# Head turns and group statistics of an attention layer moved from TensorE to VectorE in a four-layer image kernel

**Profiler page.** How to read it: one execution, slowest core, us unless ns; L and a number is a source line. 1 busy time by engine, 2 the same in 40 slices (tenths; PEclk the granted TensorE clock), 3 DMA queues, 4 the chain that set the end, 5 groups by cost and what they waited for, 6 DMA issues and landing times.

```text
span 152.3 us, 3718 instructions
## 1 busy us (share of the span) xinstructions
PE 146.1 (96%) x1405; PEld 114.5 (75%) x1405; DVE 104.0 (68%) x265; ACT 109.1 (72%) x261; POOL 51.7 (34%) x115
## 2 busy tenths in 40 slices
PE   7989999999999999999999999999999999999992
PEld 4679989877778679767766668767677657799991
DVE  0569999999996797648996279549876213255643
ACT  3589889764779756984688854796278896768870
POOL 6566984673344411622231031350200000725100
PEclk9999999999999999999999999999999999999999
DMA  5960000000000000000000000000000010000013
GB/s 148 336 273 4 9 0 0 0 2 4 2 2 4 0 2 6 0 0 2 6 4 4 4 0 0 9 0 4 4 0 4 8 40 0 34 4 34 0 37 136
DMA packets 2800, 4.30 MB, mean 28 GB/s; under 512 B 352, under 2 KB 2272, under 8 KB 2784
## 3 DMA queue, kind: packets, MB, share of 16 engines
q1 hardware_dynamic: 2496, 3.87, 7.3%
q10 hardware_dynamic: 288, 0.21, 0.4%
HBM read 2.90 MB, written 1.05 MB: 26 GB/s over the span
## 4 chain that ended last, share of the span: by engine, by line
PE 87%; DMA 4%; DVE 2%; ACT 2%; SPq 1%; issue 1%; POOL 1%; DVEq 0%
PE psum L647 11%; PE psum L658 10%; PE psum L626 9%; PE psum L553 5%; PE psum L573 5%; DMA tab<-in_weights 4%; PE psum L602 3%; PE psum L699 3%; PE psum L544 3%; PE psum L518 2%; PE psum L685 2%; PE psum L728 2%; PE psum L535 2%; PE psum L563 2%; PE psum L669 2%; PE psum L720 2%
## 5 line engine op out<-in xcount | busy, mean ns | idle before, releaser
L1148 DVE TENSOR_REDUCE nmax<-psum 128x4 f32<-128x1024 f32 x32 | 38.1, 1215 | 8.9 <-PE psum L626 8.8
L907 ACT ACTIVATE pT<-psum 128x1024 f32<-128x1024 f32 x32 | 31.4, 1026 | 3.6 <-PE psum L647 3.5
L647 PE MATMUL psum<-qk 32*128 32x256 f32 (+1 forms) x256 | 18.3, 400 | 0.1
L626 PE MATMUL psum<-qk 16*128 16x256 f32 (+1 forms) x256 | 18.1, 396 | 0.3 <-issue 0.3
L658 PE MATMUL psum<-pT,vaug_all 128*32 128x256 f32 x256 | 15.7, 382 | 0.0
L383 POOL TENSOR_SCALAR mv<-mv 128x1 f32<-128x1 f32 x16 | 6.2, 386 | 27.2 <-DVE mv L1088 27.0
L327 POOL TENSOR_TENSOR rstd<-vare,half 128x1 f32<-128x1 f32 x16 | 10.8, 678 | 12.3 <-DVE vare L1101 12.3
L626 PEld LDWEIGHTS psum<-qk 16*128 16x128 f32 (+1 forms) x256 | 11.8, 184 | 4.2 <-ACT pT L907 1.0
L647 PEld LDWEIGHTS psum<-qk 32*128 32x128 f32 (+1 forms) x256 | 11.6, 184 | 4.4 <-issue 1.5
L333 POOL COPY zE<-zE 128x17 f32<-128x17 f32 x8 | 1.6, 200 | 38.4 <-ACT zE L924 38.4
L658 PEld LDWEIGHTS psum<-pT,vaug_all 128*32 128x32 f32 x256 | 7.4, 109 | 6.2 <-issue 1.7
(11 more groups left out here) (160 smaller groups left out, 353.9 us busy)
## 6 DMA issues: line engine op xcount, KB each, us to landing
out<-x SPq DMA_DIRECT2D x8, 128.0 KB, 1.9
...
qk<-stage_all SPq DMA_DIRECT2D x16, 8.0 KB
...
```

Of the source, the lines that this page charges most:

```text
L626: last = mm(bank[(b0, b1)[j // 2] + j % 2][:, u * TOK:(u + 1) * TOK], at[:, u, 0, :], at[:, :, 1, :], start=True, stop=True)
L647: last = mm(bank[(b0, b1)[j // 2] + j % 2][:, m * TOK:(m + 1) * TOK], at[:, m, 1, :], at[:, :, 0, :], start=True, stop=True)
L907: go(pT[g](i)[:, 2 * k:2 * k + 2].rearrange("p j m t -> p j (m t)"), pair(home["st", g, i][k]), ACT.Exp).then_inc(s["exp" + "EO"[g]], 1)
L1148: v.tensor_reduce(nmax2(i)[:, g, 2 * k:2 * k + 2, :], pair(home["sm", g, i][k]).rearrange("p j (u m) -> p j u m", u=TILES), AX.X, ALU.max, ...
```

**Old kernel.**

| | us |
|---|---|
| median of 3 runs | 154.07 |
| lowest and highest run | 153.34 and 155.71 |
| profiled execution, its own time | 154.05 |
| profiled execution, span of the trace | 152.3 |
| TensorE busy | 146.1 (96%) |
| ScalarE busy | 109.1 (72%) |
| VectorE busy | 104.0 (68%) |
| GpSimd busy | 51.7 (34%) |

**Computes.**

```python
# group norm (L1: g = 32 groups of 4 channels, L2: g = 16 groups of 8)
xg = x.reshape(B, H, W, g, C // g)
mean = jnp.mean(xg, axis=(1, 2, 4), keepdims=True)
var = jnp.var(xg, axis=(1, 2, 4), keepdims=True)
xn = ((xg - mean) * jax.lax.rsqrt(var + EPS)).reshape(B, H, W, C) * scale + bias
# L2, n = 8 heads, hd = 16
qkv = jnp.einsum('bhwc,cd->bhwd', xn, w_qkv)
qkv = qkv.reshape(B, H * W, n, 3 * hd).transpose(0, 2, 3, 1).reshape(B * n, 3 * hd, H * W)
q, k, v = jnp.split(qkv, 3, axis=1)
scores = jax.nn.softmax(jnp.einsum('bcq,bck->bqk', q, k) * hd ** (-0.5), axis=-1)
o = jnp.einsum('bqk,bck->bqc', scores, v)
o = o.reshape(B, n, H * W, hd).transpose(0, 2, 1, 3).reshape(B, H, W, C)
out = jnp.einsum('bhwc,cd->bhwd', o, w_out) + b_out + skip
```

**Change tried.** The heads of L2 keep their natural order in the values and in the output weights. Both `pv` products of an image go to the two halves of one PSUM bank. VectorE transposes that bank in blocks of 32 x 32 to SBUF (`turned`); there a partition holds a position, and the sums of weights stand beside the values. VectorE divides, and transposes the quotient back in 32 x 32 blocks (`back`), which gives the 128 channels on partitions again. `ot`, `ont` and ScalarE's copies `oc` and `onc` go; ScalarE copies only the turned input (`x2c`), 256 columns for 512, straight to the tile to which the projection is added.

For the group norms VectorE joins the per-channel statistics of 2, 4 and (L2) 8 neighbouring partitions by shuffles within 32 partitions, and one aggregate over all of them gives mean and variance of the group; the averaging matmuls, the mean square on GpSimd and the variance step go, and their two 128-column matrices are not loaded. All engines have new lists of steps; of them only a few lines of VectorE's stand here.

```diff
-    (("mean1", P), ("w1_q", C), ("w1_k", C), ("w1_v", C), ("w1_qT", C), ("w1_kT", C), ("w1_vT", C), ("w1_o", C),
+    (("w1_q", C), ("w1_k", C), ("w1_v", C), ("w1_qT", C), ("w1_kT", C), ("w1_vT", C), ("w1_o", C),
      ("gamma_wide", C)),
-    (("mean2", P), ("w2_q", C), ("w2_k", C), ("w2_v", C), ("w2_o", C)),
+    (("w2_q", C), ("w2_k", C), ("w2_v", C), ("w2_o", C)),
...
-    order = [SETS * j + g for g in range(SETS) for j in range(QUADS)]
     at("w2_q")[:] = heads[:, :, 0].reshape(C, C)
     at("w2_k")[:] = heads[:, :, 1].reshape(C, C)
-    at("w2_v")[:] = heads[:, order, 2].reshape(C, C)
-    at("w2_o")[:] = t["L2_conv_w_out"].reshape(HEADS, HD, C)[order].reshape(C, C)
+    at("w2_v")[:] = heads[:, :, 2].reshape(C, C)
+    at("w2_o")[:] = t["L2_conv_w_out"]
...
-        bn = [ring(f"bn{k}", [P, 6]) for k in (1, 2)]
-        mv = [ring(f"mv{k}", [P, 2]) for k in (1, 2)]
-        nvar, vare, rstd = ([ring(f"{n}{k}", [P, 1]) for k in (1, 2)]
-                                      for n in ("nvar", "vare", "rstd"))
+        bn = [ring(f"bn{k}", [P, 6 * GROUPS_OF[k - 1]]) for k in (1, 2)]
+        mv, vare, rstd = ([ring(f"{n}{k}", [P, w]) for k in (1, 2)] for n, w in (("mv", 2), ("vare", 1), ("rstd", 1)))
...
-        oT = [ring(f"oT{g}", [P, TOK]) for g in range(SETS)]
-        oinv = ring("oinv", [P, TILES, HEADS])
-        on = ring("on", [P, TILES, HEADS, HD])
-
-        onT = ring("onT", [P, 2 * TOK])
+        BLOCKS = TOK // 32
+        oB = ring("oB", [P, SETS, BLOCKS, 32])
+        oinv = ring("oinv", [P, SETS, BLOCKS])
+        on = ring("on", [P, BLOCKS, SETS, HD])
+        onT = ring("onT", [P, TOK])
...
-            def mean_square(i, layer, *marks):
-                after(marks)
-                pool.wait_ge(s[f"mv{layer}"], i + 1)
-                m = mv[layer - 1](i)
-                gp.tensor_scalar(m[:, 1:2], m[:, 0:1], m[:, 0:1], m[:, 1:2], ALU.mult, ALU.add).then_inc(s[f"ms{layer}"], 1)
-
...
-            def gm1(i, *marks):
-
-                freed(*marks)
-                pe.wait_ge(s["ms1"], i + 1)
-                mm(bank[home["o0", i]][:, TOK:TOK + 2], w("mean1"), mv[0](i), start=True, stop=True).then_inc(s["gm1"], 1)
-
...
                 home["x2t", i] = b
                 pe.wait_ge(s["x2b"], i + 1)
                 for u in range(TILES):
-                    last = tr(bank[b][:, TOK + u * P:TOK + (u + 1) * P], x2b(i)[:, u * P:(u + 1) * P], ident)
+                    last = tr(bank[b][:, u * P:(u + 1) * P], x2b(i)[:, u * P:(u + 1) * P], ident)
                 last.then_inc(s["x2T"], 1)
...
-            def gm2(i, *marks):
-
-                freed(*marks)
-                if i == 0:
-                    pe.wait_ge(s["tab3"], 16)
-                pe.wait_ge(s["ms2"], i + 1)
-                mm(bank[home["o1", i]][:, TOK:TOK + 2], w("mean2"), mv[1](i), start=True, stop=True).then_inc(s["gm2"], 1)
...
-            def pv(i, g, b, *marks):
-                freed(*marks)
-                home["pv", g, i] = b
+            def pv(i, g, *marks):
+
+                marks = list(marks)
+                if g == 0:
+                    home["pv", i] = marks.pop(0)
+                freed(*marks)
+                b = home["pv", i]
                 pe.wait_ge(s["vaug"], i + 1)
                 pe.wait_ge(s["exp" + "EO"[g]], 2 * i + 2)
                 for m in range(TILES):
                     for j in range(QUADS):
-                        last = mm(bank[b][32 * j:32 * j + 32, 0:TOK], vaug_all[:, i % SLOTS, m, QUADS * g + j, :],
+                        last = mm(bank[b][32 * j:32 * j + 32, g * TOK:(g + 1) * TOK], vaug_all[:, i % SLOTS, m, SETS * j + g, :],
                                   pT[g](i)[:, j, m, :], start=(m == 0), stop=(m == TILES - 1))
                 last.then_inc(s["pv" + "EO"[g]], 1)
-
-            def ot(i, b, *marks):
-                freed(*marks)
-                home["ot", i] = b
-                pe.wait_ge(s["oTE"], i + 1)
-                pe.wait_ge(s["oTO"], i + 1)
-                for u in range(TILES):
-                    for g in range(SETS):
-                        last = tr(bank[b][:, (2 * u + g) * P:(2 * u + g + 1) * P], oT[g](i)[:, u * P:(u + 1) * P], ident)
-                last.then_inc(s["oTT"], 1)
-
-            def ont(i, *marks):
-
-                freed(*marks)
-                pe.wait_ge(s["on"], i + 1)
-                for u in range(TILES):
-                    last = tr(bank[home["x2t", i]][:, u * P:(u + 1) * P], on(i)[:, u].rearrange("p h d -> p (h d)"), ident)
-                last.then_inc(s["onT_ps"], 1)
...
-            def oc(i, g, *marks):
-                after(marks)
-                act.wait_ge(s["pv" + "EO"[g]], i + 1)
-                copy(oT[g](i), bank[home["pv", g, i]][:, 0:TOK]).then_inc(s["oT" + "EO"[g]], 1)
-
-            def onc(i, *marks):
-
-                after(marks)
-                act.wait_ge(s["onT_ps"], i + 1)
-                copy(onT(i), bank[home["x2t", i]][:, :]).then_inc(s["onT"], 1)
+            def x2c(i, *marks):
+                after(marks)
+                act.wait_ge(s["x2T"], i + 1)
+                copy(x3(i).rearrange("p u c -> p (u c)"), bank[home["x2t", i]][:, 0:TOK]).then_inc(s["x2c"], 1)
...
-                v.bn_stats(bn[layer - 1](i), x0T(i)).then_inc(s[f"bn{layer}"], 1)
+                v.bn_stats(bn[layer - 1](i)[:, 0:6], x0T(i)).then_inc(s[f"bn{layer}"], 1)
+
+            def join(i, layer, n):
+
+                b = bn[layer - 1](i)
+                return v.stream_shuffle(b[:, 6 * n:12 * n], b[:, 0:6 * n], [r ^ n for r in range(32)])
+
+            def sh1(i, layer, *marks):
+                after(marks)
+                dve.wait_ge(s[f"bn{layer}"], i + 1)
+                join(i, layer, 1).then_inc(s[f"twos{layer}"], 1)
+
+            def sh2(i, layer, *marks):
+                after(marks)
+                dve.wait_ge(s[f"twos{layer}"], i + 1)
+                join(i, layer, 2).then_inc(s[f"fours{layer}"], 1)
+
+            def sh3(i, layer, *marks):
+                after(marks)
+                dve.wait_ge(s[f"fours{layer}"], i + 1)
+                join(i, layer, 4).then_inc(s[f"eights{layer}"], 1)
 
             def mean(i, layer, *marks):
-                after(marks)
-                dve.wait_ge(s[f"bn{layer}"], i + 1)
+
+                after(marks)
+                dve.wait_ge(s["fours1" if layer == 1 else "eights2"], i + 1)
                 v.bn_aggr(mv[layer - 1](i), bn[layer - 1](i)).then_inc(s[f"mv{layer}"], 1)
 
-            def variance(i, layer, *marks):
-
-                after(marks)
-                dve.wait_ge(s[f"gm{layer}"], i + 1)
-                g = bank[home[f"o{layer - 1}", i]][:, TOK:TOK + 2]
-                v.tensor_scalar(nvar[layer - 1](i), g[:, 0:1], g[:, 0:1], g[:, 1:2], ALU.mult, ALU.subtract
-                                ).then_inc(s[f"nvar{layer}"], 1)
-
             def variance_eps(i, layer, *marks):
                 after(marks)
-                dve.wait_ge(s[f"nvar{layer}"], i + 1)
-                v.scalar_tensor_tensor(out=vare[layer - 1](i), in0=nvar[layer - 1](i), scalar=0.0, in1=col(f"eps{layer}"),
-                                       op0=ALU.min, op1=ALU.subtract, reverse1=True).then_inc(s[f"vare{layer}"], 1)
+                dve.wait_ge(s[f"mv{layer}"], i + 1)
+                k = layer - 1
+                v.tensor_scalar(vare[k](i), mv[k](i)[:, 1:2], (EPS1, EPS2)[k], None, ALU.add).then_inc(s[f"vare{layer}"], 1)
 
             def normalised(i, layer, *marks):
 
                 after(marks)
                 dve.wait_ge(s[f"rstd{layer}"], i + 1)
                 k = layer - 1
-                mean_of_group = bank[home[f"o{k}", i]][:, TOK:TOK + 1]
-                v.tensor_scalar(xn[k](i), x0T(i), mean_of_group, rstd[k](i), ALU.subtract, ALU.mult
+                v.tensor_scalar(xn[k](i), x0T(i), mv[k](i)[:, 0:1], rstd[k](i), ALU.subtract, ALU.mult
...
+            def turned(i, *marks):
+
+                after(marks)
+                dve.wait_ge(s["pvE"], i + 1)
+                dve.wait_ge(s["pvO"], i + 1)
+                v.transpose(oB(i).rearrange("p g b r -> p (g b r)"), bank[home["pv", i]][:, :]).then_inc(s["oB"], 1)
+
             def oinv_out(i, *marks):
                 after(marks)
-                dve.wait_ge(s["oTT"], i + 1)
-                v.reciprocal(oinv(i), bank[home["ot", i]][:, :].rearrange("p (u h d) -> p u h d", u=TILES, h=HEADS)[:, :, :, HD]
-                             ).then_inc(s["oinv"], 1)
+                dve.wait_ge(s["oB"], i + 1)
+                v.reciprocal(oinv(i), oB(i)[:, :, :, HD]).then_inc(s["oinv"], 1)
 
             def on_out(i, *marks):
                 after(marks)
                 dve.wait_ge(s["oinv"], i + 1)
-                v.tensor_tensor(on(i), bank[home["ot", i]][:, :].rearrange(
-                    "p (u h d) -> p u h d", u=TILES, h=HEADS)[:, :, :, 0:HD],
-                    oinv(i).unsqueeze(3).to_broadcast((P, TILES, HEADS, HD)), ALU.mult).then_inc(s["on"], 1)
```

(179 more changed lines are left out.)

88 lines of the change are left out of this document (3 added, 85 removed).

**Effect.** The edit saved 5.5% of the run time.

The changed kernel takes 145.22 us (median of 4, 144.92 to 145.76) beside 153.99 us before; the ratio is 0.9448, with a 95% interval of 0.9403 to 0.9493. In the profiled execution the span went from 152.3 to 143.4 us.

What follows compares the result with a forecast made beforehand. TensorE, busy 146.09 of 152.3 us, was taken as the bound. Of 10 us taken off it, 3 are given back to waits on VectorE: 154.07 less 7 is 147.0 us, range 142.5 to 152.5.

Steps and rivals of the forecast that it cites:

- The main cause: On TensorE, busy 146.09 of 152.3 us and taken as the bound: removing head turns and averaging matmuls shortens the time.
- The size of what leaves TensorE: Head turns 4.8 us, turn back 3.1, averaging matmuls 2.7 each for L2 and L1: 13.3 us occupancy, estimated as 10 us.
- the discount: On TensorE: 13.3 us of removed occupancy counted as 10 us because neighbours overlap (32 instructions of 273 ns occupy 4.8 us).
- What VectorE takes on: Turns 8.2 us and shuffles 7.2 us added, variance step 4.5 us gone: net about 11 us, VectorE some 115 us.
- The block turns: On VectorE: 128x512 out of PSUM at 0.68 us, the turn back about half; 8.2 us for eight images.
- The shuffles: On VectorE: forty small shuffles at the price of a small aggregate, 0.18 us, making 7.2 us.
- the give-back: Early stretch and while scores are made: VectorE nearly full, score maxima later, TensorE waits; 3 us of the 10 lost.
- The rival named: Shuffles and block turns cost twice the bound; VectorE gains about 26 us, time near 157 us; slower by over 2%: 0.11.

**Why the prediction was right, and where its sum was off.**

**The main cause: work left the engine that sets the end.** The forecast was that TensorE, busy 146.1 of 152.3 us, bounds the kernel, and that turns and averaging matmuls taken off it shorten the time. That was right. TensorE's busy time fell by 9.8 us and the span by 8.9. With as many unread turns and matmuls put back on TensorE, and all else as changed, the kernel took 153.44 us where it had taken 145.22 us, next to 153.88 us before the change. All the rest of the change (new orders, ScalarE's 8.2 us less work, the shorter path of the statistics, the smaller tables, and VectorE's added work against them) is therefore worth about half a per cent together; single items of it may cancel. With the turns alone put back it took 150.24 us: about 5 us of the gain are the head turns and about 3 us the statistics' matmuls.

**The size of what leaves TensorE** was forecast as 10 us: 13.3 us of occupancy of four groups, less the overlap of neighbours. Busy time fell by 9.8, and 8.8 came back with the work. The reason given for the discount, that 32 instructions of 273 ns occupy 4.8 us, does not carry it: a group's busy time counts such overlap once already. The overlap between one group and the next, which the discount needs, stood in no row, so that the 10 came out close is in part luck.

**What VectorE takes on** was forecast as 11 us net, as a sum of records. By that sum it was 12.0 us (118.0 to 130.0); but records that follow each other overlap, and VectorE's busy time rose by 6.5 us only. The block turns cost about what a pass over as many columns does: 706 ns for 128x512 out of PSUM and 434 ns for 128x256, 9.1 us in all for 8.2 forecast. The shuffles were forecast at 7.2 us and have 6.5 us in the rows. The wider aggregates, 4.7 us for 2.8, had no term.

The Trainium skill, "VectorE: DVE Perf Modes", section "The three transpose paths", says that VectorE turns only independent blocks of 32x32, useful for some layouts and useless for others, and its section "Rules for kernel authors" sends a 128x128 transpose to TensorE if a destination in PSUM will do. This kernel has a layout where blocks suffice: a head's values and its sum lie within 32 rows, the division needs only a position beside its sum, and the second turn undoes the first. Here 9.1 us on VectorE stood in for 7.9 us of TensorE occupancy, both over eight images.

**The step that failed is the give-back.** Of the 10 us, 3 were to be lost, in the early stretch and while scores are made, because score maxima would come late from a VectorE over nine tenths busy and TensorE would wait. From 30 to 70 us VectorE really was that full (37.84 of 40 us), and yet TensorE idled 0.41 us there where it had idled 0.16. From 70 to 120 us VectorE was busy 37.86 of 50 us, and TensorE idled 1.22 us where it had idled 1.07. Over the whole span TensorE's idle time grew by 0.9 us, a figure good to one or two us. This term, mis-sized by some 2 us, is nearly all of the distance from 147.0 us forecast to 145.22 us measured. What failed is the way from a full VectorE to a waiting TensorE: without the shuffles and wide aggregates, with VectorE at 106.0 us instead of 110.5, the kernel took 145.19 us, so this part of VectorE's new work hides whole. The block turns were never taken away, and what they cost beside TensorE is not shown.

**The rival named, block turns and shuffles at twice their price,** would have put VectorE at some 130 us and meant 157 us. When they were really done twice VectorE was busy 119.7 us and the time was 151.19 us: still faster than before, so the rival had the direction of the loss but not its size. A fear of VectorE was not idle: with the turns doubled, 8.6 us of rows and 7 us of busy time, the kernel took 147.92 us if the second turns stood behind the handover to TensorE and 150.08 us if they stood ahead of it. For work placed as here VectorE's room thus ends somewhere between its present load and 7 us more, and the place in the chain mattered as much as the amount.
